# Small heads: the projection of V moves in front of the value products, copies and orders change

### What is the reference?

```python
x = x + _L0_attn_ref(_layernorm(x), Wqkv_w, Wqkv_b, out_w, out_b, distance_decay)
x = x + _L0_xattn_ref(_layernorm(x), ctx_1024, ctx_1024, mask, Wq, bq, Wk, bk, Wv, bv, Wo, bo, ln_g, ln_b)
...
# self: scores = q k^T / sqrt(8) * decay(|i-j|);  out = softmax(scores) v;  out @ out_w.T + out_b
# cross: keys and values from ctx (4 heads of K and V, each used by 4 heads of Q), causal and input mask,
#        layer norm on the output, then Wo
```

### Which lines change?

TensorE: the four V matmuls leave `project` and become a stage of their own, `project_v`, between `out_project` and `values`, for the same item (i-2). It waits for `k_ready`, that is, for ScalarE's copy of K of the same item, since both use one bank. K's matmul now increments `k_made`, V's last one `v_made`. ScalarE: `kv_copy` is split into `k_copy` (first in the step) and `v_copy` (behind `p_copy`), and the exponential moves from the front to the end of the step. VectorE: `softmax` is split into `weigh` and `maximum`, `divide` into `invert` and `divide`; the order becomes `weigh`, `q_copy`, `maximum`, `residual`, `aggregate`, `sums`, `invert`, `divide`. The waits that held back a new load or a new x copy until K and V were made now go by `v_made`. `x_transpose` of item 71 waits for all additions to x. No arithmetic is added or removed.

```diff
--- before.py
+++ after.py
@@ -334,7 +334,8 @@
         ctx_loaded = [sem(f"ctx_loaded{n}") for n in range(4)]
         xn_ready, xt_made, xt_ready = sem("xn_ready"), sem("xt_made"), sem("xt_ready")
         q_made, q_ready = sem("q_made"), sem("q_ready")
-        kv_made, k_ready, v_ready, km_ready = sem("kv_made"), sem("k_ready"), sem("v_ready"), sem("km_ready")
+        k_made, v_made = sem("k_made"), sem("v_made")
+        k_ready, v_ready, km_ready = sem("k_ready"), sem("v_ready"), sem("km_ready")
         s_made, s_taken, mx_ready = sem("s_made"), sem("s_taken"), sem("mx_ready")
         half_taken, decay_ready = sem("half_taken"), sem("decay_ready")
         sub_ready, p_ready = sem("sub_ready"), sem("p_ready")
@@ -391,7 +392,7 @@
                 sp.dma_start(rows.rearrange("(q r) c -> q r c", q=P), zero_rows[:]).then_inc(zeros_stored, 16)
             for t in range(NT):
                 if t >= 4:
-                    sp.wait_ge(kv_made, NT + t - 3)
+                    sp.wait_ge(v_made, NT + t - 3)
                 sp.dma_start(ctx_t[:, t % 4, :], k.in_ctx_t[t]).then_inc(ctx_loaded[t % 4], 16)
             sp.wait_ge(later_loaded, 16 * len(k.later_loads))
             sp.wait_ge(zeros_stored, 16 * (2 * NT // ZEROED))
@@ -463,6 +464,8 @@
                 pe.wait_ge(xn_ready, n + 1)
                 if late(n, 1):
                     pe.wait_ge(xt_ready, n)
+                if isinstance(n, int) and n == NT + 7:
+                    pe.wait_ge(x_added, NT)
                 pe.transpose(xt_ps, xn[:, v % 2], k.ident[:]).then_inc(xt_made, 1)
 
             def fold_means():
@@ -475,7 +478,7 @@
                 pe.matmul(score_ps, mean_rows[:], k.f0_rw[:], start=True, stop=True).then_inc(means_made, 1)
 
             def project(n, t, v, cross):
-                wq, wk, wv = (k.x_wq, k.x_wk, k.x_wv) if cross else (k.a_wq, k.a_wk, k.a_wv)
+                wq, wk = (k.x_wq, k.x_wk) if cross else (k.a_wq, k.a_wk)
                 pe.wait_ge(xt_ready, n + 1)
                 if late(n, 1):
                     pe.wait_ge(q_ready, n)
@@ -489,13 +492,18 @@
                 if cross:
                     pe.wait_ge(ctx_loaded[v % 4], 16 + 4 * (t - v % 4))
                 kv = ctx_t[:, v % 4] if cross else xt[:, v % 2]
-                pe.matmul(ps_kv[:, 0], wk[:], kv, start=True, stop=True)
+                pe.matmul(ps_kv[:, 0], wk[:], kv, start=True, stop=True).then_inc(k_made, 1)
+
+            def project_v(n, t, v, cross):
+                wv = k.x_wv if cross else k.a_wv
+                kv = ctx_t[:, v % 4] if cross else xt[:, v % 2]
+                pe.wait_ge(k_ready, n + 1)
                 for b in range(2):
 
                     for half in range(2):
                         mm = pe.matmul(ps_kv[half * SEQ:(half + 1) * SEQ, 1 + b], kv[:, b * SEQ:(b + 1) * SEQ],
                                        wv[:, half], start=True, stop=True)
-                mm.then_inc(kv_made, 1)
+                mm.then_inc(v_made, 1)
 
             def scores(n, t, v, cross):
                 pe.wait_ge(q_ready, n + 1)
@@ -552,7 +560,7 @@
 
             def step(i, u, cross):
                 for stage, behind in ((scores, 4), (project, 2), (o_transpose, 8), (x_transpose, 1), (p_transpose, 6),
-                                      (out_project, 8), (values, 7)):
+                                      (out_project, 8), (project_v, 2), (values, 7)):
                     n = i - behind
                     if has(n, ITEMS):
                         over = is_cross(n, cross)
@@ -573,15 +581,18 @@
             def x_copy(n, t, v, cross):
                 act.wait_ge(xt_made, n + 1)
                 if late(n, 2):
-                    act.wait_ge(kv_made, n - 1)
+                    act.wait_ge(v_made, n - 1)
                 act.copy(xt[:, v % 2], xt_ps).then_inc(xt_ready, 1)
 
-            def kv_copy(n, t, v, cross):
-                act.wait_ge(kv_made, n + 1)
+            def k_copy(n, t, v, cross):
+                act.wait_ge(k_made, n + 1)
                 if late(n, 2):
                     act.wait_ge(km_ready, n - 1)
                 act.activation(k_sb[:, v % 2], ps_kv[:, 0], ACT.Identity, bias=(k.x_bk if cross else k.a_bk)[:])\
                    .then_inc(k_ready, 1)
+
+            def v_copy(n, t, v, cross):
+                act.wait_ge(v_made, n + 1)
                 if late(n, SLOTS):
                     act.wait_ge(o_made, n - SLOTS + 1)
                 act.copy(vbd[:, v, :, :, :, 0:D0], ps_kv[:, 1:3].rearrange("p b (n h d) -> p b n h d", h=2, d=D0))\
@@ -608,8 +619,8 @@
                 act.activation(ot_sb[:, v % 2], ot_ps, ACT.Identity, bias=k.a_bv[:]).then_inc(ot_ready, 1)
 
             def step(i, u, cross):
-                for stage, behind in ((exponential, 5), (o_copy, 8), (x_copy, 1), (kv_copy, 2), (p_copy, 6),
-                                      (normalise, 0)):
+                for stage, behind in ((k_copy, 2), (o_copy, 8), (x_copy, 1), (p_copy, 6), (v_copy, 2), (normalise, 0),
+                                      (exponential, 5)):
                     n = i - behind
                     if has(n, ITEMS):
                         over = is_cross(n, cross)
@@ -626,7 +637,7 @@
 
         @block.vector
         def _(dve):
-            def softmax(n, t, v, cross):
+            def weigh(n, t, v, cross):
                 dve.wait_ge(s_made, n + 1)
                 if late(n, 4):
                     dve.wait_ge(pt_made, n - 3)
@@ -644,6 +655,8 @@
                     decays = bc(decay_all[:].rearrange("p h s -> p (h s)"), 1, 2)
                     dve.tensor_tensor(by_group[:, 0:2], s_ps[:, 0:2], decays, ALU.mult).then_inc(half_taken, 1)
                     dve.tensor_tensor(by_group[:, 2:4], s_ps[:, 2:4], decays, ALU.mult).then_inc(s_taken, 1)
+
+            def maximum(n, t, v, cross):
                 dve.wait_ge(s_taken, n + 1)
                 dve.tensor_reduce(mx[:, v % 4], sd[:, v % 4], AX.X, ALU.max).then_inc(mx_ready, 1)
 
@@ -662,9 +675,11 @@
                 dve.tensor_tensor(k.x_bo_all[:], k.x_bo[:], shift_ps, ALU.add).then_inc(centred, 1)
                 dve.tensor_tensor(k.f0_rw_centred[:], k.f0_rw[:], score_ps, ALU.subtract).then_inc(centred, 1)
 
-            def divide(n, t, v, cross):
+            def invert(n, t, v, cross):
                 dve.wait_ge(o_made, n + 1)
                 dve.reciprocal(rec[:, v % 2], o_ps[:, :, D0]).then_inc(rec_ready, 1)
+
+            def divide(n, t, v, cross):
                 if late(n, 2):
 
                     if is_cross(n - 2, cross):
@@ -707,7 +722,8 @@
             rest = loaded_half(dve)
 
             def step(i, u, cross):
-                for stage, behind in ((aggregate, 9), (softmax, 4), (residual, 8), (sums, 8), (q_copy, 2), (divide, 7)):
+                for stage, behind in ((weigh, 4), (q_copy, 2), (maximum, 4), (residual, 8), (aggregate, 9), (sums, 8),
+                                      (invert, 7), (divide, 7)):
                     n = i - behind
                     if has(n, ITEMS):
                         over = is_cross(n, cross)
```

### What did one profiled run look like?

How to read it: one execution, slowest core, us unless ns; L and a number is a source line. 1 busy time by engine, 2 the same in 40 slices (tenths; PEclk the granted TensorE clock), 3 DMA queues, 4 the chain that set the end, 5 groups by cost and what they waited for, 6 DMA issues and landing times. The chain is left out here.

```text
span 1940.8 us, 63428 instructions
## 1 busy us (share of the span) xinstructions
PE 1657.9 (85%) x24717; PEld 1377.0 (71%) x24719; DVE 1471.5 (76%) x3151; ACT 961.1 (50%) x2012; POOL 1406.9 (72%) x1253
## 2 busy tenths in 40 slices
PE   4999999999998826699999999999998689267776
PEld 2777777777776725577777888888887579267675
DVE  6888888888886771688998888888887566845454
ACT  3677777777774322354445444444444441234343
POOL 3777777877785455688989988888887358656655
PEclk9999999999997957799999999999999789678888
DMA  8000032000000042444443443343343156521211
GB/s 248 10 7 8 8 120 73 18 17 15 15 16 3 1 136 70 104 120 114 120 120 96 97 97 97 97 97 96 96 98 83 52 180 197 161 69 58 61 55 41
DMA packets 155071, 154.03 MB, mean 79 GB/s; under 512 B 37246, under 2 KB 106944, under 8 KB 154160
## 3 DMA queue, kind: packets, MB, share of 16 engines
q1 hardware_dynamic: 140528, 130.91, 24.9%
q0 software_dynamic: 6704, 15.61, 2.8%
q10 hardware_dynamic: 7696, 5.71, 1.1%
HBM read 58.77 MB, written 26.71 MB: 44 GB/s over the span
## 5 line engine op out<-in xcount | busy, mean ns | idle before, releaser
L1437 POOL TENSOR_TENSOR wa_rot<-wa_rot,wa_cross 128x1024 f32<-128x1024 f32 x128 | 305.3, 2385 | 51.1 <-DVE wa_cross L1649 50.8
L412 POOL TENSOR_TENSOR sa_sd<-sa_sd,sa_mx 128x1024 f32<-128x1024 f32 x128 | 243.5, 1903 | 133.1 <-DVE sa_mx L648 132.2
L592 ACT ACTIVATE sa_sd<-sa_sd 128x1024 f32<-128x1024 f32 x128 | 135.7, 1060 | 114.5 <-POOL sa_sd L412 111.5
L1646 DVE TENSOR_TENSOR wa_rot<-wa_ps_qk,cos 128x1024 f32<-128x1024 f32 x128 | 155.7, 1217 | 40.2 <-PE wa_ps_qk L1503 40.1
L1602 ACT COPY wa_pt<-wa_ps_svt 128x1024 f32<-128x1024 f32 x64 | 64.9, 1014 | 229.4 <-PE wa_ps_svt L1539 229.4
L648 DVE TENSOR_REDUCE sa_mx<-sa_sd 128x16 f32<-128x1024 f32 x128 | 156.2, 1220 | 4.4
L1443 POOL TENSOR_TENSOR wa_sd<-wa_sd,wa_mx 128x1024 f32<-128x1024 f32 x64 | 121.9, 1905 | 38.2 <-DVE wa_mx L1662 38.2
L534 PEld LDWEIGHTS sa_ps_o<-sa_vbd,sa_pt 128*64 128x64 f32 x4096 | 132.9, 140 | 19.7 <-issue 12.0
L534 PE MATMUL sa_ps_o<-sa_vbd,sa_pt 128*64 128x18 f32 x4096 | 145.7, 214 | 0.8 <-DVE sa_o L675 0.8
L1503 PE MATMUL wa_ps_qk<-wa_xt,l_wk 128*128 128x128 f32 x1024 | 133.5, 284 | 11.7 <-DVE wa_cross L1649 11.6
L419 POOL TENSOR_TENSOR sa_km<-sa_k,head_mask 128x512 f32<-128x512 f32 x128 | 135.4, 1058 | 7.3 <-ACT sa_k L583 6.9
(11 more groups left out here) (312 smaller groups left out, 4311.9 us busy)
## 6 DMA issues: line engine op xcount, KB each, us to landing
wa_whole<-wa_rot SPq DMA_DIRECT2D x1024, 64.0 KB, 2.0
choice_dram<-sa_zero_rows SPq DMA_DIRECT2D x32, 256.0 KB, 3.4
choice<-choice_dram SPq DMA_DIRECT2D x32, 256.0 KB, 3.6
x_res<-in_x_dram SPq DMA_DIRECT2D x16, 256.0 KB, 6.8
sa_ctx_t<-in_ctx_t_dram SPq DMA_DIRECT2D x64, 64.0 KB, 1.8
c_index<-in_index_dram SPq DMA_DIRECT2D x2, 2048.0 KB, 7.8
xn_dram<-c_xn SPq DMA_DIRECT2D x16, 256.0 KB, 2.9
cs_ctx_t<-in_ctx_t_dram SPq DMA_DIRECT2D x16, 256.0 KB, 3.0
```

The costliest lines, as they stand in the source:

```text
L412: pool.tensor_tensor(sd[:, v % 4], sd[:, v % 4], mx[:, v % 4].unsqueeze(2).to_broadcast([P, H0, SEQ]), ALU.subtract).then_inc(sub_ready, 1)
L592: act.activation(sd[:, v % 4], sd[:, v % 4], ACT.Exp, scale=scale).then_inc(p_ready, 1)
L1437: pool.tensor_tensor(rot[n][:, v % 2], rot[n][:, v % 2], cross[n][:], ALU.add)\
L1646: dve.tensor_tensor(rot[n][:, v % 2].rearrange("p f j t -> p (f j) t"), src.rearrange("p f j t -> p (f j) t"), bc(k.cos[:], 1, 2 * QUADS), ...
```

### How long did it take before?

| what | value |
|---|---|
| median of the runs | 1889.69 us |
| profiled execution, its span | 1940.8 us |
| PE busy over the span | 85% (1657.9 us) |
| weight loads (PEld) busy | 71% |
| DVE busy | 76% |
| POOL busy | 72% |
| ACT busy | 50% |

### What was expected?

PE's own chain was taken to bound self steps, a loop through ScalarE's copy of P the cross steps. Self -0.6, cross -2.5, fill +1.4 sum to -1.7 us: 1888.0 us from 1889.69, range 1880.5 to 1899.

### What happened to the run time?

New time over old: 0.9919, so faster.

| what | before | after |
|---|---|---|
| median of the runs, us | 1889.95 | 1875.46 (1874.58 to 1877.73) |
| ratio after / before, 95% interval | | 0.9919 [0.9896, 0.9943] |
| small-head stage, first to last matmul, us | 597 | 582 |
| fill, steps 0 to 13 from the first scores, us | 63.43 | 64.87 |
| 55 self steps, us | 252.90 | 245.72 |

The change makes the kernel 14.5 us faster (0.8%); I had forecast 1.7 us, and a range from 1880.5. The other stages last the same within 1 to 4 us, except that the last one took 229 us in the one profiled execution of before and 177 in every other profile; that is the 51 us by which that span stood above the median. What follows is of the small-head stage, except where the wide attention is named.

The account below looks back on a forecast made before the run.

Parts of the forecast that it names:

- The gate: Before P's transposes: they wait for VectorE to read the scores, starting 1.63 us after them in self, 1.69 in cross.
- The second rival: Steady steps: the wait before P's transposes isn't felt, PE stays back to back; 39 us less, 1851; chance 0.04.
- Two signs: PE's row at P's transposes: idle about 0.2 us released by L645 in self, 0.4 by L635 in cross.
- The first rival: Value products behind V: entry costs more, V's price 0.47 to 0.62 us; at 0.57 +10.6 us, 1898.6; chance 0.17.
- What bounds the kernel before, self half: Self steps: PE's own chain of work sets the period, 4.58 us start to start, no row showing idle time.
- The 1.17 from the value products to the next scores: Last term of the new step's sum, 1.17 us, read from a self step before and used in both halves.
- The 0.39 from the output projection to V: Self step, term of the new period's sum: output projection to V, 0.39 us, read before as output projection to value products.
- the third rival: Steady steps: the wait binds, but parts behind it close up by 0.05 to 0.1 us; 8 us, 1880; chance 0.17.
- The mask: VectorE, one self step in four: the mask operation opens the wait 0.10 us later, now exposed, 12 steps x 0.10.
- The fill: Start of the small-head stage: V joins a loop through VectorE, +2.0 us, 0.6 back; +1.4, between 0 and 3.
- The covers: Work moved on ScalarE, VectorE, GpSimd and SyncE, and the added `x_added` wait, stay hidden behind other work: all 0.
- Theory C: Raised after the result, for the steady halves: each part of the change does something of its own (fewer shape changes, new orders).

Follow-up runs that it names:

- after with the half gate: The changed kernel, but VectorE's first product (in cross the first two masked sums) waits for two of the four groups of scores: 1869.81 us, ratio 0.9882.

### Why was the prediction right or wrong, point by point?

**The gate: right.** P's transposes at 1.63 in self and 1.69 in cross, to the hundredth, from the earlier trace rows. The second rival, that it wouldn't be felt, is false, and halving the gate shortens every plain step by what it opens sooner. Two signs came out smaller than forecast: in cross the row shows 0.26 us of idle time and not 0.4, and in self it names none where I had put 0.2 (0.08 between the modelled ends).

**The first rival, a dear entry of the value products behind V: false.** V to the value products takes 0.49; my lower bound was 0.47. Two operations of one shape show no surcharge.

**What bounds the kernel before, self half: wrong, and this is the step that failed.** The prediction read from the earlier trace rows that PE's own chain of work sets the period, since no row showed idle time. In fact the loop through ScalarE's copy of P set it: with that copy alone moved ahead, the step fell from 4.58 to 4.467 with PE's work unchanged. The row's ends are modelled: the value products are shown from 253.84 to 254.95, right up to the scores at 255.01, while the copy of P that released the scores had ended 0.26 ahead of them. The prediction had seen the same wait in the cross half, where it had a name. The Trainium skill, "Perfetto Trace Analysis", section "Summary: the profiler window per engine type", says that TensorE's reported end is an estimate; the row agrees.

**The terms that came from it.** The 1.17 from the value products to the next scores held that wait; without it, it is 0.99 (504.72 against 503.73 above). The 0.39 from the output projection to V is 0.32 where the copy of O has ended at least 0.49 us before the projection. In the table:

| term, self step | forecast | measured |
|---|---|---|
| scores to P's transposes | 1.63 | 1.63 |
| to the output projection | 0.90 | 0.91 |
| to V | 0.39 | 0.32 |
| to the value products | 0.47 | 0.49 |
| to the next scores | 1.17 | 0.99 |
| period | 4.56 | 4.33 |

The measured terms are means of plain steps and lie within 0.01 of the rows above.
In cross the last term (0.18 less) and V (0.02 more) make 4.167 out of 4.32. These terms are 55 x 0.23 = 12.6 us in self (the four steps with cross scores took 4.39 instead of 4.62) and 51 x 0.15 = 7.7 in cross. In self the mask takes 4.9 of it back, and in each half about 1 us more goes into single longer steps, so that the halves lie 6.6 and 6.7 us below their forecasts of 252.3 and 220.6. The prediction used 1.17 in both halves, though it had worked out that ScalarE's loop "binds no more": if that loop doesn't bind, a term read while it bound can't stay as it was. The same inconsistency is why the third rival, at 0.05 to 0.1 a step, was too small.

**The mask: wrong the other way.** Counted as 0.10 a step for 12 steps, it cost 0.51 in a plain mask step. Moving it to the middle of the step took 5.4 us off. I had its duration from before, where the overlap with the subtraction was short (0.16 us), and didn't ask what it would stand beside at its new time.

**The fill: right in size, in part by luck.** +1.4 us forecast, +1.4 measured. But one step alone took 7.75 us, much of it at the lower clock (0.76 over the step). In after with the half gate the same step took 6.10 at a clock of 1.00. By stretches, before and then after:

```profile
45.00:60.00 15.00, 14.31 (x213) 11.09 (x211) 12.34 (x41) 9.30 (x20) 8.63 (x8) 0.91 0.21 70
```

```profile
45.00:60.00 15.00, 13.14 (x200) 11.03 (x198) 11.28 (x36) 8.99 (x18) 8.36 (x7) 0.77 0.16 50
```

The granted clock was 0.77 there against 0.91 in before, and 1.00 in the kernel with the mask moved. That with the half gate had 1.00 too, and its fill still took 65.09, with other steps longer. How much of the +1.4 is the clock's stays open, and the reasons given for it are not shown.

**The covers: right.** No idle time ahead of V or of the scores names ScalarE or GpSimd in the steady steps of after, the four steps that GpSimd bounds take 4.47 to 4.65 (4.52 to 4.66 in before), and the added `x_added` wait shows nowhere. It was not tried by itself.

**The sum.** Steady halves -7.2 and -9.1, fill +1.4, last eight steps -0.6: -15.5 us from the first scores to the last in the profiles. Behind the last scores the drain is 1.1 us longer, and the whole stage comes to -14.5, as the times do. Theory C has its part: the move and the orders are each worth about 0.4%.

### What carries over to other kernels?

Where PE's row shows no idle time, compare the end of each possible releaser with PE's next start: the same gap as at a place where the wait is named (0.26 us from the copy of P to the scores here) can mean the same wait, hidden under a modelled end; moving the releaser alone, as here the copy of P, shows whether it does. When a change takes a wait off the path, read every term of the new sum again for what it still holds of the old wait. And ask of an operation that is moved, or whose surroundings move, what runs on the neighbouring engine at its new time, for its duration in the trace may be that neighbour's.

### What did the runs show of the hardware that I had not expected?

A VectorE operation on two SBUF tensors (0.41 us at its quickest) lasts up to 1.82 us beside a GpSimd operation, and ended 0.26 to 0.30 us behind GpSimd's in 184 of 191 cases, whatever the overlap. GpSimd pays too: the operation on K that follows the subtraction takes 1.22 us instead of 1.04 where a mask ends 0.3 us inside it. Two more instructions a step for PE left the plain steps where they stand as they were, but cost 80 to 100 us in a later loop of the same engine, with gaps of about 5 us a pass, a lower granted clock behind them, and 118 (with after's program 100) more packets in the instruction queue. And waiting for half of the scores instead of all opened the gate by only 0.067 us, a tenth of the scores' 0.69.
